# Running sum as a VectorE scan, and the exponentials of the rounded attention one head at a time

## The diff under test

In the running sum all three projections put the features on the partitions, so a batch's tokens lie along the free axis. Keys and values get a PSUM bank each. One product of 128x512 replaces two of 128x256, and two scans on VectorE (128x256 each) replace the triangular matmuls; the factor goes into ScalarE's copy of the queries. VectorE's order of steps changes: products, scans and gate of batch b now stand ahead of the normalisation of batch b-1.

In the rounded attention the two quarters of the second token tile are no longer subtracted into SBUF: VectorE writes the negated maximum, and ScalarE takes the exponential from PSUM head by head (8 activations of 128x64 a quarter) with that maximum as bias, and adds up each row by `accum_out`. The first tile is done as before. The softmax scale goes into the block-diagonal mask for the keys.

```diff
@@ running_sum
-        bank_kv = [c.psum(f"rs_kv{t}") for t in range(2)]
-        bank_q, bank_c = c.psum("rs_q", (P, DC, S)), c.psum("rs_c", (P, DC, S))
+        bank_k, bank_v, bank_q = (c.psum("rs_" + n, (P, DC, S)) for n in "kvq")
...
-        k = c.sb("rs_k", [P, 2, D])
-        kv = [c.sb(f"rs_kv_sb{p}", [P, 2, D]) for p in range(2)]
+        k, kv, sums = (c.sb("rs_" + n, [P, DC, S]) for n in ("k_sb", "kv_sb", "sums"))
...
                 def project(b):
...
-                    for t in range(2):
-                        if b.past(1):
-                            eng.wait_ge(dve_kv, b.back(1).count(2, t + 1))
+                    if b.past(1):
+                        eng.wait_ge(act_k, b.back(1).count(1, 1))
+                    for j in range(DC):
                         for i in range(DC):
-                            last = eng.matmul(bank_kv[t][:, :], x[:, i, t * P:(t + 1) * P], c.r_kv[:, i, :],
+                            last = eng.matmul(bank_k[:, j, :], c.r_kv[:, i, j * P:(j + 1) * P], x[:, i, :],
                                               start=i == 0, stop=i == DC - 1)
-                        last.then_inc(pe_kv, 1)
+                    last.then_inc(pe_k, 1)
+                    if b.past(1):
+                        eng.wait_ge(dve_kv, b.back(1).count(KV, 1))
+                    for j in range(DC):
+                        for i in range(DC):
+                            last = eng.matmul(bank_v[:, j, :], c.r_kv[:, i, D + j * P:D + (j + 1) * P], x[:, i, :],
+                                              start=i == 0, stop=i == DC - 1)
+                    last.then_inc(pe_v, 1)
...
-                def add_up(b):
-                    eng.wait_ge(dve_kv, b.count(2, 2))
-                    if b.past(1):
-                        eng.wait_ge(dve_o, b.back(1).count(1, 1))
-                    for j in range(DC):
-                        cols = slice(j * P, (j + 1) * P)
-                        eng.matmul(bank_c[:, j, :], kv[b.par][:, 0, cols], c.tri[:, :], start=True, stop=False)
-
-                        last = eng.matmul(bank_c[:, j, P:], kv[b.par][:, 1, cols], c.tri[:, 0:P], start=False, stop=True)
-                    last.then_inc(pe_c, 1)
-
-                laps(eng, [(project, (0,)), (out, (1,)), (add_up, (0,)), (norm.pe(eng), (2,)), (turn_weights, (0,))], B)
+                laps(eng, [(project, (0,)), (out, (1,)), (norm.pe(eng), (2,)), (turn_weights, (0,))], B)
...
-                    eng.activation(q[b.par][:, :, :], bank_q[:, :, :], ACT.Copy).then_inc(act_q, 1)
+                    eng.activation(q[b.par][:, :, :], bank_q[:, :, :], ACT.Copy, scale=D ** 0.5 / S).then_inc(act_q, 1)
...
+                    eng.tensor_tensor(kv[:, :, :], bank_v[:, :, :], k[:, :, :], ALU.mult).then_inc(dve_kv, 1)
+
+                def add_up(b):
+                    eng.wait_ge(dve_kv, b.count(KV, 1))
+                    if b.past(1):
+                        eng.wait_ge(dve_o, b.back(1).count(1, 1))
+                    for j in range(DC):
+                        eng.tensor_tensor_scan(sums[:, j, :], c.ones[:, :], kv[:, j, :], 0.0, ALU.mult, ALU.add).then_inc(dve_kv, 1)
...
-                    eng.tensor_tensor(o_t[b.par][:, :, :], bank_c[:, :, :], q[b.par][:, :, :],
+                    eng.tensor_tensor(o_t[b.par][:, :, :], sums[:, :, :], q[b.par][:, :, :],
                                       ALU.mult).then_inc(dve_o, 1)
-                laps(eng, [(products, (0,)), *((step, (1,)) for step in norm.dve(eng)), (gate, (0,)), (round_weights, (0,))], 4)
+                laps(eng, [(products, (0,)), (add_up, (0,)), (gate, (0,)), *((step, (1,)) for step in norm.dve(eng)), (round_weights, (0,))], 4)
@@ rounded_attention
-        SUMS, SOFT = 2 * QUARTERS + 2, 2 * QUARTERS + 3
+        PEAKED, SOFT = (2, 4, 5, 6), 8
...
                     if t:
-                        eng.wait_ge(dve_soft, a.count(SOFT, 2 * j + 2))
+                        eng.wait_ge(dve_soft, a.count(SOFT, PEAKED[j]))
                     elif a.past(1):
-                        eng.wait_ge(dve_soft, a.back(1).count(SOFT, 2 * (DC + j) + 2))
+                        eng.wait_ge(act_exp, a.back(1).count(QUARTERS, DC + j + 1))
...
                 def exps(a, n):
                     t, j = divmod(n, DC)
-                    eng.wait_ge(dve_soft, a.count(SOFT, 2 * n + 2))
+                    eng.wait_ge(dve_soft, a.count(SOFT, PEAKED[n]))
                     part = probs[a.par][:, t, HB * j:HB * (j + 1), :]
-                    eng.activation(part, part, ACT.Exp, scale=HD ** -0.5).then_inc(act_exp, 1)
+                    if not t:
+                        last = eng.activation(part, part, ACT.Exp)
+                    else:
...
+                        for i in range(HB):
+                            h = HB * j + i
+                            last = eng.activation(part[:, i, :], bank_s[j][:, i * CTX:(i + 1) * CTX], ACT.Exp,
+                                                  bias=peak[:, t, h:h + 1], accum_out=total[:, t, h:h + 1])
+                    last.then_inc(act_exp, 1)
...
+                    if t:
+                        if a.past(1):
+                            eng.wait_ge(act_exp, a.back(1).count(QUARTERS, n + 1))
+                        eng.tensor_reduce(peak[:, t, heads], scores, AX.X, ALU.max, negate=True).then_inc(dve_soft, chain.one())
+                        return
...
-                    eng.tensor_reduce(total[:, t, :], probs[a.par][:, t, :, :], AX.X, ALU.add).then_inc(dve_soft, chain.one())
-                    if t:
+                    if not t:
+                        eng.tensor_reduce(total[:, t, :], probs[a.par][:, t, :, :], AX.X, ALU.add).then_inc(dve_soft, chain.one())
+                    else:
```

More of the change, by code:

```diff
@@ L1432, in running_sum @@
         c.stack = stack
-        bank_kv = [c.psum(f"rs_kv{t}") for t in range(2)]
-        bank_q, bank_c = c.psum("rs_q", (P, DC, S)), c.psum("rs_c", (P, DC, S))
+        bank_k, bank_v, bank_q = (c.psum("rs_" + n, (P, DC, S)) for n in "kvq")
         bank_y, bank_t = c.psum("rs_y", (P, 2, D)), c.psum("rs_t")
         side = [c.psum(f"rs_side{n}") for n in range(2)]
-        k = c.sb("rs_k", [P, 2, D])
-        kv = [c.sb(f"rs_kv_sb{p}", [P, 2, D]) for p in range(2)]
+        k, kv, sums = (c.sb("rs_" + n, [P, DC, S]) for n in ("k_sb", "kv_sb", "sums"))
         q = [c.sb(f"rs_q_sb{p}", [P, DC, S]) for p in range(2)]
+        KV = 1 + DC
         o_t = [c.sb(f"rs_o_t{p}", [P, DC, S]) for p in range(2)]
-        pe_kv, act_k, dve_kv = c.sem("rs_pe_kv"), c.sem("rs_act_k"), c.sem("rs_dve_kv")
-        pe_q, act_q, pe_c = c.sem("rs_pe_q"), c.sem("rs_act_q"), c.sem("rs_pe_c")
+        pe_k, pe_v, act_k, dve_kv = c.sem("rs_pe_k"), c.sem("rs_pe_v"), c.sem("rs_act_k"), c.sem("rs_dve_kv")
+        pe_q, act_q = c.sem("rs_pe_q"), c.sem("rs_act_q")
         dve_o, pe_y = c.sem("rs_dve_o"), c.sem("rs_pe_y")
@@ L1542, in keep @@
                 def keep(b):
[L1543 to L1547, removed]
+                    eng.wait_ge(pe_k, b.count(1, 1))
+                    if b.past(1):
+                        eng.wait_ge(dve_kv, b.back(1).count(KV, 1))
+                    eng.activation(k[:, :, :], bank_k[:, :, :], ACT.Copy).then_inc(act_k, 1)
                     eng.wait_ge(pe_q, b.count(1, 1))
@@ L1566, in products @@
                 def products(b):
[L1567 to L1571, removed]
+                    eng.wait_ge(act_k, b.count(1, 1))
+                    eng.wait_ge(pe_v, b.count(1, 1))
+                    if b.past(1):
+                        eng.wait_ge(dve_kv, b.back(1).count(KV, KV))
+                    apart(c, eng)
+                    eng.tensor_tensor(kv[:, :, :], bank_v[:, :, :], k[:, :, :], ALU.mult).then_inc(dve_kv, 1)
+                def add_up(b):
+                    eng.wait_ge(dve_kv, b.count(KV, 1))
+                    if b.past(1):
+                        eng.wait_ge(dve_o, b.back(1).count(1, 1))
+                    for j in range(DC):
+                        eng.tensor_tensor_scan(sums[:, j, :], c.ones[:, :], kv[:, j, :], 0.0, ALU.mult, ALU.add).then_inc(dve_kv, 1)
                 def gate(b):
-                    eng.wait_ge(pe_c, b.count(1, 1))
+                    eng.wait_ge(dve_kv, b.count(KV, KV))
                     eng.wait_ge(act_q, b.count(1, 1))
@@ L1793, in exps @@
                     t, j = divmod(n, DC)
-                    eng.wait_ge(dve_soft, a.count(SOFT, 2 * n + 2))
+                    eng.wait_ge(dve_soft, a.count(SOFT, PEAKED[n]))
                     part = probs[a.par][:, t, HB * j:HB * (j + 1), :]
-                    eng.activation(part, part, ACT.Exp, scale=HD ** -0.5).then_inc(act_exp, 1)
+                    if not t:
+                        last = eng.activation(part, part, ACT.Exp)
+                    else:
+                        if a.past(1):
+                            eng.wait_ge(dve_soft, a.back(1).count(SOFT, SOFT))
+                        if a.past(2):
```

(12 more changed lines are left out.)

## The computation

```python
def _L1_attn_ref(x, Wq, Wk, Wv, Wo):
    q, k, v = (jnp.einsum('bsd,ed->bse', x, w) for w in (Wq, Wk, Wv))
    denom = jnp.sqrt(jnp.float32(x.shape[-1])) / seq
    kvt = jnp.cumsum(k * v, axis=-2) * denom
    vhat = q * kvt
    return jnp.einsum('bse,fe->bsf', vhat, Wo)

def _L1_xattn_ref(x, cond, wq, bq, wkv, bkv, wp, bp):
    q = _qdq(x) @ _qdq(wq).T + bq
    k, v = jnp.split(cond @ wkv.T + bkv, 2, axis=-1)
    ...
    attn = jax.nn.softmax(jnp.einsum('bnhd,bmhd->bhnm', q, k) * scale, axis=-1)
    o = jnp.einsum('bhnm,bmhd->bnhd', attn, v).reshape(B, N, C)
    return _qdq(o) @ _qdq(wp).T + bp
```

## Where the time went without the edit

| | before |
|---|---|
| median of 3 runs | 1085.56 us (1084.36 to 1087.75) |
| profiled execution | 1084.01 us, its span 1082.2 us |
| TensorE, VectorE, ScalarE busy over the span | 908.6, 616.4, 379.9 us |
| running sum, 668.48 to 685.75 us (two rounds): TensorE, VectorE, ScalarE busy | 17.27, 7.57, 4.04 us of 17.27 |
| 742 to 845 us in the rounded attention: TensorE, VectorE, ScalarE busy | 83.37, 84.86, 45.12 us of 103 |
| rounded attention: starts of the fourth quarter's maximum (VectorE, L1857) in three rounds | 760.01, 777.72 and 797.13 us |
| granted TensorE clock in those two stretches | 1.00 and 0.93 of full speed |

### Profiler output for the unedited kernel

The page is one execution under the profiler, slowest core; times in us unless marked ns, Lnnn a source line. Parts: engine busy times, 40 slices in busy tenths (PEclk is TensorE's granted clock), DMA queues, the critical chain, the costliest instruction groups (busy, mean ns, idle before and its releaser), DMA issues. The chain is left out here.

```text
span 1082.2 us, 15359 instructions
## 1 busy us (share of the span) xinstructions
PE 908.6 (84%) x4732; PEld 670.9 (62%) x4732; DVE 616.4 (57%) x1492; ACT 379.9 (35%) x887; POOL 346.2 (32%) x418
## 2 busy tenths in 40 slices
PE   7747999969997899999999899588788599999940
PEld 6524555647766677778878577345455388777720
DVE  5756899933444775555562254378888383323235
ACT  4324666733333333213231022144444133333322
POOL 8401222220110231121220011254432137777733
PEclk9878999979998999999999899788989789999975
DMA  6753232006000000000000500000001130333334
GB/s 252 229 135 110 91 96 76 2 22 277 1 0 1 1 1 1 1 1 1 0 0 1 243 1 1 0 1 20 29 31 40 39 157 22 100 105 102 103 123 148
DMA packets 35444, 69.34 MB, mean 64 GB/s; under 512 B 4400, under 2 KB 27312, under 8 KB 34480
## 3 DMA queue, kind: packets, MB, share of 16 engines
q1 hardware_dynamic: 29744, 55.76, 15.1%
q0 software_dynamic: 5632, 12.72, 4.0%
HBM read 49.46 MB, written 18.87 MB: 63 GB/s over the span
## 5 line engine op out<-in xcount | busy, mean ns | idle before, releaser
L1120 PE MATMUL ff_u<-XT,pack 128*128 128x256 f32 (+1 forms) x640 | 147.0, 383 | 16.1 <-DVE ff_hidden L1306 15.4
L1120 PEld LDWEIGHTS ff_u<-XT,pack 128*128 128x128 f32 x640 | 118.8, 190 | 40.6 <-DVE ff_hidden L1306 24.6
L680 DVE TENSOR_REDUCE at_neg_max<-at_row 128x2 f32<-128x512 f32 x128 | 84.8, 677 | 33.6 <-PE at_row L508 33.2
L238 POOL TENSOR_SCALAR n_spread<-n_moments 128x2 f32<-128x2 f32 x40 | 9.0, 224 | 279.8 <-DVE n_moments L212 279.7
L1179 ACT ACTIVATE ff_act<-ff_u 128x256 f32<-128x256 f32 (+1 forms) x80 | 33.8, 426 | 168.0 <-PE ff_u L1120 167.9
L626 ACT ACTIVATE at_probs<-at_col 128x512 f32<-128x512 f32 x128 | 69.5, 595 | 52.0 <-PE at_col L523 51.9
L1143 PE MATMUL ff_y<-pack,ff_hidden 128*128 128x256 f32 x368 | 81.1, 380 | 1.9 <-DVE ff_hidden L1313 1.9
L1143 PEld LDWEIGHTS ff_y<-pack,ff_hidden 128*128 128x128 f32 x368 | 69.3, 190 | 11.7 <-DVE ff_hidden L1313 2.7
L1306 DVE TENSOR_TENSOR ff_hidden<-ff_act,ff_u 128x256 f32<-128x256 f32 x64 | 26.7, 417 | 75.9 <-ACT ff_act L1179 75.9
L2338 PE MATMUL mx<-pack,ex_x_t 128*128 x192 | 65.5, 464 | 0.6 <-ACT ex_x_t L2398 0.6
L777 POOL DMA_DIRECT2D qs<-at_turned_max x32 | 17.3, 545 | 125.5 <-ACT at_turned_max L649 125.5
(11 more groups left out here) (308 smaller groups left out, 1995.0 us busy)
## 6 DMA issues: line engine op xcount, KB each, us to landing
pack<-in_pack SPq DMA_DIRECT2D x1, 6424.0 KB, 18.2
pack<-in_pack SPq DMA_DIRECT2D x1, 4352.0 KB, 14.2
rows<-X SPq DMA_DIRECT2D x16, 256.0 KB, 2.3
m_down<-in_pack SPq DMA_DIRECT2D x1, 4096.0 KB, 12.4
pack<-expert_out SPq DMA_DIRECT2D x8, 512.0 KB, 4.0
parts_q<-ph_parts_q SPq DMA_DIRECT2D x8, 384.0 KB, 2.8
parts_k<-ph_parts_k SPq DMA_DIRECT2D x8, 384.0 KB, 3.6
qs<-parts_q SPq DMA_DIRECT2D x16, 192.0 KB
```

What stands on the lines that cost most here:

```text
L680: eng.tensor_reduce(neg_max[:, t, G * g + 2 * pair:G * g + 2 * pair + 2], bank_row[:, 2 * pair:2 * pair + 2, :], AX.X, ALU.max, negate=Tru ...
L1120: last = eng.matmul(bank_u[u % 2][:, w, :], weights[:, i, col:col + P], c.XT[:, bass.ds(i * B * S + S * b.n, S)], start=i == 0, stop=i == ...
```

## On the chip

The kernel now needs 1.7% less time.

The changed kernel takes 1067.58 us (median of 4 runs, 1066.07 to 1068.91); the kernel before took 1085.86 us beside it (median of 4). The ratio is 0.983, 95% interval 0.981 to 0.985: 18.3 us less, a faster kernel. The span of the profiled execution fell from 1082.2 to 1065.8 us, by 16.4 us.

A forecast was written before the change was run, and what follows sets the result against it. TensorE was taken to pace the running sum, and VectorE to work nearly all of a rounded-attention round. 1085.6 - 9 (running sum) - 6 (attention) = 1070.6, say 1070 us, range 1060 to 1081.

The forecast's parts named there:

- TensorE sets the pace of the running sum, and 1.31 us a batch leave: Running sum: TensorE has no idle time before its matmuls; without the triangular ones eight batches give about 10.5 us.
- VectorE holds two scans, 0.7 to 1.4 us, inside the round: Running sum: VectorE, busy 7.57 of 17.27 us, takes two scans a batch and stays inside about 7.4 us.
- The stage gives 9 us: Running sum: gain counted for the whole stage, 9 us, against about 10.5 us of matmul time leaving TensorE.
- The rounded attention gives 7 us in its rounds and loses 1 us in its drain: Rounded attention: about 0.9 us gained a round, 7 us in eight rounds, less 1 us for a longer drain.
- The term for ScalarE's pair of activation and read: Rounded attention: a 128x64 activation plus accumulator read costs about 0.4 us, a quarter 3.2 us instead of 0.63.
- the 1 us that was to be returned: Rounded attention: VectorE waits for ScalarE's last quarter before the reciprocal, giving back about 1 us of 1.9 us a round.
- VectorE works nearly all of a round: Rounded attention, kernel before: VectorE is at work for nearly all of a 17.71 us round.
- The loss of 1 us in a longer drain: Rounded attention: a longer drain takes 1 us from the 7 us gained in the rounds.
- The strongest way to a slower kernel: Both stages: no overlap, quarter 4.2 us, rounds 1.5 us longer, slow scan eats running sum's gain: 1093 us; chance slower 0.08.

## Looking back

### Why the prediction was right, and where it was not

The forecast was 1070 us, 15.6 us less, within 1060 to 1081; the kernel took 1067.6 us, 18.3 us less. The main cause of the gain is that the triangular matmuls left TensorE in the running sum: with that stage's change alone the kernel took 1074.3 us, ratio 0.990, and one batch takes 7.35 us of an engine without gaps instead of 8.64. The second cause is that VectorE lost a subtraction and a sum on the chain that sets a round of the rounded attention: with that change alone the kernel took 1075.3 us, ratio 0.991, and a round takes 16.19 us instead of 17.71. The total came out close because the two parts missed by little and on the same side: the running sum gave 11 us net where 9 were forecast, and the attention 6.6 where 6 were, the latter by luck, since both of its terms were wrong.

*TensorE sets the pace of the running sum, and 1.31 us a batch leave.* Right. The round fell by 1.29 us, and with VectorE's new order but the old matmuls it stayed at 8.63 us.

*VectorE holds two scans, 0.7 to 1.4 us, inside the round.* Right, at the upper end: 1.3 us for the two. With the scans left out the round was still 7.34 us. The forecast also allowed for the two rounds that round weights; TensorE loses 0.76 us in one of them.

*The stage gives 9 us.* Mis-sized: it gave 12.0 us, the same with this part alone. Of that, 8.1 us lie between the first and the last batch's first projection, which fits the forecast. The other 3.9 us lie in the drain, the end of the stage in which no new batch is projected, where I counted only the last batch's 1.3 us. The step I missed is that the last gate, VectorE's multiplication by the queries, no longer stands behind the normalisation of batch 6. The new order with the old matmuls made the drain 2.5 us shorter. Part of it is clock: before, TensorE idles 3.20 us ahead of the last output projection and needs 3.65 us for it, at a granted clock of 0.51; after, it idles 0.93 us and needs 1.96. But the kernel does not keep all of the 12.0 us: 0.9 us comes back ahead of the first maximum of the next stage, where TensorE's clock then rises later, so the running sum is worth about 11 us.

*The rounded attention gives 7 us in its rounds and loses 1 us in its drain.* The sum of 6 was close (6.6 us from the first maximum to the last reciprocal, and 7.8 us with this part alone), but both terms were wrong.

- The term for ScalarE's pair of activation and read was mis-sized: 0.29 us from one head to the next, not 0.4, and 2.3 us a quarter (eight heads), not 3.2. I had taken off the overlap between two records once; there are two such overlaps in a pair. So in the full rounds the reciprocal does not wait at all, and the 1 us that was to be returned is not. VectorE's stretch from the fourth maximum to the first step of the next round fell by the full 1.91 us (6.51 to 4.60); 0.4 us came back in another way, told below. A round gained 1.5 us, not 0.9. From the second batch's reciprocal (of its row sums) to the last one's the stage gave 12.0 us, 1.7 of them by the clock, as the third point tells. That VectorE works nearly all of a round was read too high: it was busy 15.3 of 17.7 us, but its chain did set the round.
- The loss of 1 us in a longer drain was at the wrong end: behind the last reciprocal the kernel takes 245.44 us instead of 245.16. The loss came at the start, where the way to the first reciprocal grew by 0.8 us and the interval from the first batch's reciprocal to the second's by 4.6 us, since ScalarE's copy of the next batch's rows stands behind 16 activations while the pipeline is not yet full. TensorE idled 3.51 us for it and then ran at a granted clock of 0.50. With that copy ahead of the last quarter the interval was 12.19 us instead of 15.95, and the projection behind it took 1.99 us instead of 3.78.
- One source of gain was in no term. The kernel before has one round of 19.41 us among rounds of 17.7, in which TensorE's output projection takes 3.57 us instead of 1.89. With the running sum changed alone there is one such round too (19.37 us), and with VectorE's new order alone (19.35 us); with the row sums back on VectorE one interval is 18.74 us. In the traces of the kernels with the whole change to the attention that projection takes 1.89 us in every full round. So 1.7 us of the gain came from TensorE's clock; why it falls in that one round is not shown.

*The strongest way to a slower kernel*, a pair without overlap, a quarter of 4.2 us and a slow scan, did not happen: a quarter takes 2.3 us and the two scans 1.3 us. Its price does not come out of its own terms either: eight rounds of 1.5 us on top of 1085.6 us are 1097.6 us, not 1093.

Once the heads go one by one, it is worth little to let ScalarE add up the rows as well (`accum_out`). With these sums back on VectorE the full rounds were 0.86 us longer, but the first interval 4.0 us shorter, and the kernel took 1069.3 us, ratio 0.987 against 0.983, with intervals that meet. Of the 6.4 us that `accum_out` gives in the later intervals, 4.0 are paid back at the start of the stage.

### What to carry to other kernels

Where TensorE has no gap in a stage, its columns are the price list: a sum along the free axis costs it nothing once the operands are laid out feature-major, and another engine with idle time can hold it. When a step is cut into many small instructions on an engine that works in order, look at what stands behind it in the first round, not only at the full rounds: the slack of a full pipeline is not there yet, and here TensorE ran at half its clock after it had idled 3.51 us. Look behind the stage that you shorten as well: of the 12.0 us won in the running sum, 0.9 were lost there. Price an instruction by the distance of two starts, not by its record.

### What the runs showed of the hardware

A scan of 128x256 in float32 on VectorE takes 658 to 744 ns (median 679), about what a two-input pass over 128x512 takes (0.69 us), and 1.27 us for two in a row. A two-input pass over 128x256, with one input in PSUM, takes 0.42 us in the kernel before.

ScalarE takes 0.20 us from one activation of 128x64 to the next without a row sum and 0.29 us with it, so a row sum costs 0.09 us, though the record of its read is 0.19 to 0.30 us.

A small VectorE instruction can wait inside its record for GpSimd. In the kernel after, timeline of both engines:

```profile
...
756.79 1.27 POOL L2002 TENSOR_TENSOR ra_residual<-X,pack 128x512 f32<-128x512 f32 x1
...
757.56 0.54 DVE L1907 TENSOR_SCALAR ra_o_step<-ra_o_peak 128x2 f32<-128x2 f32 x1
...
760.69 0.17 DVE L1907 TENSOR_SCALAR ra_x_step<-ra_x_peak 128x2 f32<-128x2 f32 x1
...
```

The same kind of instruction takes 0.54 us instead of 0.17 when it starts during GpSimd's addition, and its record ends 0.04 us after that one (758.10 and 758.06). It takes 0.53 or 0.54 us in seven of eight batches after, and costs about 0.4 us of each round. In the kernel before, VectorE came to it later, at 767.18 us, when GpSimd's addition (765.19 to 766.46) was over, and it took 0.17 us (0.53 us in one batch of eight, at 848.89 us, again during an addition); with the sums back on VectorE it comes later again and takes 0.17 us in all eight batches. The maximum of 0.66 us that starts at 756.87 us, in the midst of the same addition, shows no such wait. The Trainium skill, page "SBUF — State Buffer", section "Who interferes with whom", says that VectorE in a two-port mode, which `tensor_scalar` can enter, and GpSimd share a pair of ports, that whoever comes first holds it for the whole instruction, and that `tensor_reduce` does not take it. These rows agree with both; that the ports are the cause was not tested by itself.

TensorE's clock, by busy time and granted clock of one stretch of the kernel after (columns: the stretch, busy time of TensorE, its weight loads, VectorE, ScalarE and GpSimd, the granted clock as a share of full speed, DMA):

```profile
710.24:714.00 3.76, 3.76 (x9) 2.94 (x10) 1.77 (x6) 0.92 (x2) 1.65 (x2) 0.50 0.00 0
```

This is the query projection after an idle time of 3.51 us: half speed, the lower of the two levels, 1.2 GHz instead of 2.4. After idle times of 2.19 us (sums back on VectorE) and 1.30 us (copy ahead of the last quarter) the granted clock over the same matmuls is 1.00. The Trainium skill, page "TensorE: Matmul & The Clock Gate", section "What's actually happening", gives 1.2 GHz for an array that was idle, and these rows agree. The idle time just ahead does not settle the level by itself: in the kernel before, TensorE idles 2.09 us in one full round, up to two score matmuls, and the output projection behind them takes 1.89 us; in the next round it idles 2.08 us at the same place, and the projection (at 791.50 us) takes 3.57.
